# Where eight maxima stand between score pairs: regrouping one octet of an attention kernel

## The chip, the cores and the metric

The kernel runs on one core of a Trainium2 chip. The number that counts is the device time of one execution in microseconds. Three runs of the kernel before gave 2899.27, 2900.64 and 2910.23 us, so the median is 2900.64 us.

## The reference

```python
xn = layernorm(x)                                   # x: 16 x 1024 x 256, fp32
q = relu(xn @ Wq.T + bq); k = relu(keys @ Wk.T + bk); v = relu(values @ Wv.T + bv)
score = einsum('bhsd,bhtd->bhst', qh, kh) / 4       # 16 heads of 16, 1024 x 1024 per head
attn  = softmax(score)
a     = einsum('bhst,bhtd->bhsd', attn, vh)         # then a transpose and a reshape
w     = +1 or -1 by the sign of the ffn weights
out   = x + (a + xn) + clip(xn @ w.T * scale + bias, -100, 100)
```

Keys, values and the weights are shared by all 16 batch entries; only the queries differ. The softmax subtracts the maximum of each row of scores, so the kernel computes the scores twice: once to find the maxima of the rows, once for the exponentials.

## The kernel before

A batch entry is worked in two half-steps of eight heads each (`hh` 0 and 1). While one half-step's scores, exponentials and weighted sums run, the row maxima of a later half-step are computed beside them, and the dense layer, the layer norm and the query projection of the next batch entry are strewn in as "jobs". A half-step has 32 duos (`d` 0 to 31). A duo is, on TensorE:

- two score pairs (line 592): a pair is two matmuls of 51 rows by 512 columns, one in each half of the array's rows, into one of two score buffers; ScalarE then takes one exponential of 128x1024 (line 798) from it;
- one weighing (line 606): four matmuls into 32 columns each of `value_ps`, which take `probs` of the quad before and use all 128 rows of the array;
- four maxima (line 628): a maximum is one matmul of 48 rows by 512 columns in one half of the rows, into one of three ring banks; VectorE reduces the bank to one column (line 950).

Two duos hold an octet of eight maxima, places 0 to 7 of the table `OCTET`; an entry is (head of the pair, side, half of the keys). One entry is a "difference": its matmul is against `kdiff`, the difference of the two halves of the keys; ScalarE takes a Relu of it into the one buffer `excess` (line 814), and VectorE does no reduction of it. The entry (0, 0, 1) is the "joining" maximum: VectorE adds its bank to `excess` and takes the maximum of the sum in one instruction (line 926), which so serves two banks at once. Before it, VectorE's queue waits on the semaphore of the matmul and on that of the Relu (lines 945 to 947 and 925).

The ring banks go round in the order of the maxima. So a maximum may start when the bank used three maxima earlier has been read: by its reduction (`s_mx`), or, where that place was the difference, by the Relu (`s_relu`). In the same way a score pair waits for the exponential that last read its buffer (`s_probs`).

What stands where in a duo is written out in `half_step` of each engine. The table `STANDS` says how many maxima stand before and behind the weighing of an even and of an odd duo; `maxima_of` turns it into ranges. VectorE takes the maxima in the order of their numbers, ScalarE takes the difference behind the duo's exponentials. Jobs stand "between" the score pairs of a duo (query projection, transposes of the normalised rows) or "behind" the weighing (dense layer). They are in duos 2, 4, 6, 8 (dense), 11 and 13 of half-step 0 and in duos 1, 3, 7 and 9 of half-step 1. In half-step 0 VectorE also takes the layer norm's statistics (line 975) in duos 15 to 22.

Of the kernel before, what the change touches and what calls it, by code (L numbers as in the profile page):

```python
# [27 lines left out]
def attention_block(nc: bass.Bass, x, keys_t, values_t, wq_t, bq, wk_t, bk, wv_t, bv, wf_t, scale, bias, out):  # L28
# [35 lines left out]
    with ctx:  # L64
# [169 lines left out]
        def unit_of(u):  # L234

            g, a, tp = quad_of(u // GROUP)
            return 2 * g + u % 2, a, 2 * tp + u % GROUP // 2
# [24 lines left out]

        OCTET = [(1, 0, 0), (1, 1, 0), (0, 0, "difference"), (0, 1, 0), (1, 0, 1), (0, 1, 1), (0, 0, 1), (1, 1, 1)]

        STANDS = [(1, 2), (3, 2)]
        assert TILES // 8 * 8 == TILES and LEAD % 8 == 0 and sum(map(sum, STANDS)) == len(OCTET)

        def is_difference(n):  # L270
            return OCTET[n % 8][2] == "difference"

        def joins_difference(n):
            return OCTET[n % 8] == (0, 0, 1)

# [3 lines left out]

        def maxima_of(d):  # L280

            before, behind = STANDS[d % 2]
            n = LEAD + d // 2 * 8 + d % 2 * sum(STANDS[0])
            return range(n, n + before), range(n + before, n + before + behind)

        def reductions(n):

# [32 lines left out]
        def eased(hh, n):  # L320

            return hh * DIFFS + differences(n) + MORE

        def made(hh, n):

            return hh * REDS + reductions(n) - MORE

        def duo_job(hh, some, d):

            return JOBS[hh][JOB_DUOS[hh].index(d)] if some and d in JOB_DUOS[hh] else None  # L330

        def plan(hh, some, rows_duo):

            duos, tile, bank = [], hh * (UNITS + len(JOBS[0])), 0
            for d in range(DUOS):
                at = {}
                job = duo_job(hh, some, d)
                for what in ("first", "between", "second", "behind"):
                    if {"between": job and job[0] != "dense", "behind": job and job[0] == "dense"}.get(what, True):
                        at[what] = tile % 2  # L340
                        tile += 1
                for n in itertools.chain(*maxima_of(d)):
                    at[n] = bank % RING
                    bank += 1
                if d == rows_duo:
                    at["rows"] = bank % RING
                    bank += 1
                duos.append(at)
            assert bank % RING == 0
            return duos  # L350

        def place(b, hh, n):

            if n >= TILES:
                if hh == 1 and isinstance(b, int) and b == NB - 1:
                    return None
                b, hh, n = (b, 1, n - TILES) if hh == 0 else (b + 1, 0, n - TILES)
            g, st = divmod(n // 8, NST)
            i, other, th = OCTET[n % 8]
            return b, hh, g ^ other, 2 * g + i, st, th  # L360
# [195 lines left out]
        def _(pe):  # L556
# [12 lines left out]
            def next_batch():  # L569
                for held in (users, tile_users):  # L570
                    for n, (s, per, k, shift) in held.items():
                        held[n] = (s, per, k, shift - 1)

            def bank(b, n, s, per, k, shift=0):
                taken_over(users, b, n, (s, per, k, shift))
                return ring[n]

            def tile(b, n, s, per, k, shift=0):

                taken_over(tile_users, b, n, (s, per, k, shift))  # L580
                return value_ps if n is None else score_ps[n]

            def scores(b, hh, att, u, to):

                pair, a, tc = unit_of(u)
                ab, ah = att
                if u == 0:
                    pe.wait_ge(s_rows[ah], (ab + 1) * ROWS)
                ps = tile(b, to, s_probs, 2 * UNITS, (hh - 1) * UNITS + u + 1)
                for side in range(SIDES):  # L590
                    rows = slice(side * SIDE, side * SIDE + KM)
                    mm = pe.matmul(ps[:, side * BANK:(side + 1) * BANK],  # L592
                                   kstack[rows, ah * PAIRS + pair, tc * P:(tc + 1) * P],
                                   qstack[ah][rows, pair, a * BANK:(a + 1) * BANK], start=True, stop=True)
                mm.then_inc(s_scores, 1)

            def weigh(b, hh, q, c):

                g, a, tp = quad_of(q)
                if c == 0:  # L600
                    pe.wait_ge(s_probs, b * 2 * UNITS + hh * UNITS + GROUP * (q + 1))
                    if tp == 0:
                        wait(pe, s_taken, b * 8 + hh * 4 + q // 4)
                for h4 in range(GROUP):
                    side, j = h4 // 2, h4 % 2
                    mm = pe.matmul(value_ps[h4 * 32:(h4 + 1) * 32, :],  # L606
                                   vones[:, 2 * tp + c, hh * HALF + side * PAIRS + 2 * g + j, :, :],
                                   probs[:, q % 2 * GROUP + c * 2 + j, side * BANK:(side + 1) * BANK],
                                   start=(tp == 0 and c == 0), stop=(tp == NTC // 2 - 1 and c == 1))
                if c == 1:  # L610
                    mm.then_inc(s_pv, 1)

            def maxima(b, hh, n, at):

                where = place(b, hh, n)
                if where is None:
                    return
                nb, nh, side, pair, st, th = where
                if n % (TILES // 2) == 0:
                    pe.wait_ge(s_load[nh][pair // 2], nb * LOADS + LOADS)  # L620
                rows = slice(side * SIDE, side * SIDE + KS)
                if is_difference(n):
                    ps = bank(b, at[n], s_relu, 2 * DIFFS, eased(hh, n))
                    keys = kdiff[rows, nh, :]
                else:
                    ps = bank(b, at[n], s_mx, 2 * REDS, made(hh, n))
                    keys = kstack[rows, nh * PAIRS + pair, th * BANK:(th + 1) * BANK]
                pe.matmul(ps[:, :], qstack[nh][rows, pair, st * P:(st + 1) * P], keys,  # L628
                          start=True, stop=True).then_inc(s_mm, 1)

            def turn_maxima(b, hh, to):
                pe.wait_ge(s_ms, b * 2 + hh + 1)
                ps = bank(b, to, s_mrow, 2, hh + 1)

                for part in range(QUARTER // P):
                    for quarter in range(QUARTERS):
                        mm = pe.matmul(ps[quarter * 32:(quarter + 1) * 32, part * P:(part + 1) * P],  # L637
                                       mcols[:, quarter * (QUARTER // P) + part, :], identb[:, :], start=True, stop=True)
                mm.then_inc(s_mT, 1)
# [121 lines left out]
            def half_step(b, hh, now, att, last, prep, ahead):  # L761
                if hh == 0:
                    next_batch()
                some = ahead or (now and hh == 0)
                for d, at in enumerate(plan(hh, some, ROWS_DUO)):
                    job = duo_job(hh, some, d)
                    before, behind = maxima_of(d)
                    if att:
                        scores(b, hh, att, 2 * d, at["first"])
                    if "between" in at:  # L770
                        do_job(b, hh, *job, at["between"])
                    if att:
                        scores(b, hh, att, 2 * d + 1, at["second"])
                    if now:
                        for n in before:
                            maxima(b, hh, n, at)
                    if last if d < 2 else att:
                        weigh(*(last if d < 2 else att), (d // 2 - 1) % QUADS, d % 2)
                    if "behind" in at:
                        do_job(b, hh, *job, at["behind"])  # L780
                    if now:
                        for n in behind:
                            maxima(b, hh, n, at)
                        if d == ROWS_DUO:
                            turn_maxima(b, hh, at["rows"])

            run(pe, half_step)


        @block.scalar  # L790
        def _(act):
# [15 lines left out]
            def take_difference(b, hh, n, at):  # L807
                if place(b, hh, n) is None:
                    return

                before = n - OCTET.index((0, 0, "difference")) - len(OCTET) + OCTET.index((0, 0, 1))
                wait(act, s_mx, b * 2 * REDS + made(hh, before))
# [479 lines left out]
```

## Time and profile before

| | |
|---|---|
| median of three runs | 2900.64 us |
| the profiled execution | 2900.54 us, span 2898.7 us |
| TensorE (PE) busy | 2809.6 us (97%) |
| VectorE (DVE) busy | 2341.8 us (81%) |
| ScalarE (ACT) busy | 2439.8 us (84%) |
| GpSimd (POOL) busy | 938.2 us (32%) |
| chain that ended last | PE 73%, issue 11%, DVE 7%, ACT 3% |

A matmul's end is modelled, so the 97% of PE count waits inside a stream of matmuls as busy; what PE really does is read from the starts of its instructions. PEld rows are loads of weights: a load that waits for a semaphore shows by its start when the wait was over. The granted TensorE clock is 0.9 or more of full speed from the third of the 40 slices on.

### The profile page before, as it was taken

To read this page: it belongs to the slowest core of one execution; us is meant where nothing else is said; L and a number is where in the kernel's file an instruction comes from. 1 tells how busy PE (TensorE), PEld (TensorE's weight loads), DVE (VectorE), ACT (ScalarE), POOL (GpSimd) and SP (SyncE) were. 2 spreads that over 40 slices of the span, in tenths; PEclk is the share of its full clock that TensorE was granted. 3 is DMA by queue.
4 is the path that set the end of the run, shared out by engine and by line. 5 is a ranking of instruction groups with operands and counts; after the bars stand their busy time and mean duration, and the time that the engine had idled before them with its cause. 6 is when DMAs were issued, how large, how long until landed. Compare 5 with 4: busy or idle time off the path is not lost.

```text
span 2898.7 us, 61156 instructions
## 1 busy us (share of the span) xinstructions
PE 2809.6 (97%) x17860; PEld 1195.3 (41%) x17860; DVE 2341.8 (81%) x4578; ACT 2439.8 (84%) x2955; POOL 938.2 (32%) x845
## 2 busy tenths in 40 slices
PE   8899999999999999999999999999999999999996
PEld 4444444444444434444444444444444444444331
DVE  6788888888888888888888888888888888888840
ACT  4788888888888888888888888888888888888896
POOL 4304333242343314433242342414333242343001
PEclk8599999999999999999999999999999999999998
DMA  7111111121211111111111211121111121211111
GB/s 140 58 38 55 64 62 35 61 65 58 64 62 50 46 65 58 64 60 37 61 64 58 64 59 49 50 68 54 64 62 35 61 65 57 64 62 36 46 54 38
DMA packets 78637, 167.75 MB, mean 58 GB/s; under 512 B 28547, under 2 KB 32646, under 8 KB 76326
## 3 DMA queue, kind: packets, MB, share of 16 engines
q1 hardware_dynamic: 78374, 164.19, 18.8%
q8 instruction: 172, 2.82, 0.4%
q14 instruction: 91, 0.75, 0.1%
HBM read 36.71 MB, written 17.83 MB: 19 GB/s over the span
## 4 chain that ended last, share of the span: by engine, by line
PE 73%; issue 11%; DVE 7%; ACT 3%; POOL 1%; DVEq 0%; SPq 0%; DMA 0%; ACTq 0%; POOLq 0%
PE value_ps L606 27%; PE ring L628 24%; PE score_ps L592 16%; DVE mx L950 6%; ACT probs L798 3%; PE score_ps L657 1%; PE score_ps L672 1%; PE score_ps L674 1%; PE score_ps L659 1%; PE score_ps L661 1%; POOL fin L1088 1%; DVE stats L975 1%; DVE excess L926 0%; DVEq L945 0%; PE ring L637 0%
## 5 line engine op out<-in xcount | busy, mean ns | idle before, releaser
L798 ACT ACTIVATE probs<-score_ps 128x1024 f32<-128x1024 f32 x2048 | 1996.6, 1027 | 301.0 <-PE score_ps L592 292.6
L950 DVE TENSOR_REDUCE mx<-ring 128x1 f32<-128x512 f32 x2940 | 1894.0, 684 | 348.0 <-PE ring L628 335.3
L628 PE MATMUL ring<-kstack,qstack 48*128 48x512 f32 x3430 | 1125.0, 464 | 11.1 <-DVE mx L950 4.5
L606 PE MATMUL value_ps<-probs,vones 128*32 128x512 f32 x8192 | 1093.3, 606 | 0.8 <-ACT probs L798 0.3
L628 PEld LDWEIGHTS ring<-kstack,qstack 48*128 48x128 f32 x3430 | 525.5, 184 | 948.3 <-DVE mx L950 891.8
L592 PE MATMUL score_ps<-qstack,kstack 51*128 51x512 f32 x4096 | 827.0, 426 | 24.3 <-ACT probs L798 15.5
L592 PEld LDWEIGHTS score_ps<-qstack,kstack 51*128 51x128 f32 x4096 | 414.1, 186 | 262.6 <-ACT probs L798 222.2
L1088 POOL TENSOR_TENSOR dense<-dense,affine 128x512 f32<-128x512 f32 x128 | 164.1, 1282 | 869.6 <-ACT dense L848 868.2
L926 DVE CUSTOM_DVE_ANT_0 excess<-ring,excess 128x512 f32<-128x512 f32 x534 | 369.2, 691 | 78.0 <-PE ring L628 49.9
L814 ACT ACTIVATE excess<-ring 128x512 f32<-128x512 f32 x490 | 293.9, 600 | 7.6 <-PE ring L628 4.4
L606 PEld LDWEIGHTS value_ps<-probs,vones 128*32 128x32 f32 x8192 | 161.5, 108 | 288.3 <-issue 276.6
L628 PE MATMUL ring<-kdiff,qstack 48*128 48x512 f32 x490 | 243.7, 497 | 0.1
L1088 POOL TENSOR_TENSOR fin<-fin 128x1024 f32<-128x1024 f32 x32 | 76.2, 2382 | 428.2 <-DMA fin<-recip 428.1
L1088 POOL TENSOR_TENSOR varp<-meanvar,const 128x8 f32<-128x8 f32 x16 | 3.2, 201 | 500.3 <-DVE meanvar L978 500.3
L1088 POOL TENSOR_TENSOR fin<-base_cur,fin 128x1024 f32<-128x1024 f32 x32 | 93.3, 2917 | 3.7 <-POOL fin L1088 2.3
L982 DVE RECIPROCAL sums<-sums 128x64 f32<-128x64 f32 x32 | 17.4, 543 | 94.7 <-DMA sums<-fin 94.7
L628 PEld LDWEIGHTS ring<-kdiff,qstack 48*128 48x128 f32 x490 | 89.8, 183 | 0.8 <-DVE mx L950 0.5
L805 ACT ACTIVATE taken<-value_ps 128x512 f32<-128x512 f32 x128 | 77.1, 602 | 12.8 <-PE value_ps L606 12.6
L1088 POOL TENSOR_TENSOR xnT_high<-proj,const 128x1024 fp32r<-128x1024 f32 x30 | 56.9, 1897 | 92.9 <-ACT proj L833 92.9
L1088 POOL TENSOR_TENSOR xin<-xin,xn 128x1024 f32<-128x1024 f32 x32 | 76.0, 2377 | 28.6 <-DVE affine L1048 28.6
L1088 POOL TENSOR_TENSOR base_new<-xin,dense 128x512 f32<-128x512 f32 x64 | 82.2, 1285 | 2.6
L1088 POOL TENSOR_TENSOR parts<-proj,parts 128x512 fp32r<-128x512 f32 x62 | 79.5, 1282 | 4.9
(93 smaller groups left out, 1437.0 us busy)
## 6 DMA issues: line engine op xcount, KB each, us to landing
qstack<-parts SPq DMA_DIRECT2D x768, 64.0 KB, 2.5
fin<-taken SPq DMA_DIRECT2D x256, 128.0 KB, 2.9
xin<-x SPq DMA_DIRECT2D x16, 1024.0 KB, 4.9
base_cur<-base_new SPq DMA_DIRECT2D x16, 1024.0 KB, 5.4
fin<-recip SPq DMA_DIRECT2D x32, 512.0 KB
out<-fin SPq DMA_DIRECT2D x32, 512.0 KB, 2.6
qstack<-proj SPq DMA_DIRECT2D x256, 12.0 KB
kstack<-base_cur SPq DMA_DIRECT2D x16, 128.0 KB, 6.2
```

Source lines behind the costliest of these rows:

```text
L592: mm = pe.matmul(ps[:, side * BANK:(side + 1) * BANK], kstack[rows, ah * PAIRS + pair, tc * P:(tc + 1) * P], qstack[ah][rows, pair, a * BA ...
L606: mm = pe.matmul(value_ps[h4 * 32:(h4 + 1) * 32, :], vones[:, 2 * tp + c, hh * HALF + side * PAIRS + 2 * g + j, :, :], probs[:, q % 2 * GR ...
L628: pe.matmul(ps[:, :], qstack[nh][rows, pair, st * P:(st + 1) * P], keys, start=True, stop=True).then_inc(s_mm, 1)
L657: pe.matmul(ps[:, 0:BANK], wq_high[:, ic, cols], xnT_high[:, k, ic, :], start=(ic == 0), stop=False)
L659: pe.matmul(ps[:, 0:BANK], wq_high[:, ic, cols], xnT_low[:, k, ic, :], start=False, stop=False)
L661: mm = pe.matmul(ps[:, 0:BANK], wq_low[:, ic, cols], xnT_high[:, k, ic, :], start=False, stop=(ic == IC - 1))
L798: nc.scalar.activation(probs[:, q % 2 * GROUP + u % GROUP, :], score_ps[src][:, :], ACT.Exp, scale=EXP_SCALE).then_inc(s_probs, 1)
L805: nc.scalar.activation(taken[:, a % 2, :], value_ps[:, :], ACT.Copy).then_inc(s_taken, 1)
L814: nc.scalar.activation(excess[:, :], ring[at[n]][:, :], ACT.Relu).then_inc(s_relu, 1)
L926: nc.vector.tensor_tensor_reduce(out=over, in0=second, in1=over, op0=ALU.add, op1=ALU.max, scale=1.0, scalar=LOWEST, accum_out=most).then_ ...
L950: nc.vector.tensor_reduce(most, src[:, :], AX.X, ALU.max).then_inc(s_mx, 1)
L1088: return nc.gpsimd.tensor_tensor(dst, in0, in1, op)
```

## The change

The maxima are put in another order and stand at other places. The joining maximum, which was place 6 with the difference at place 2, is now place 5 with the difference at place 3. An even duo has two maxima between its score pairs, none before the weighing and two behind; an odd duo has one between the pairs, two before the weighing and one behind.

```diff
-        OCTET = [(1, 0, 0), (1, 1, 0), (0, 0, "difference"), (0, 1, 0), (1, 0, 1), (0, 1, 1), (0, 0, 1), (1, 1, 1)]
-        STANDS = [(1, 2), (3, 2)]
+        OCTET = [(1, 0, 0), (1, 1, 0), (0, 1, 0), (0, 0, "difference"), (1, 0, 1), (0, 0, 1), (0, 1, 1), (1, 1, 1)]
+        STANDS = [(2, 0, 2), (1, 2, 1)]
...
-            before, behind = STANDS[d % 2]
             n = LEAD + d // 2 * 8 + d % 2 * sum(STANDS[0])
-            return range(n, n + before), range(n + before, n + before + behind)
+            ends = [n + k for k in itertools.accumulate(STANDS[d % 2], initial=0)]
+            return [range(*ends[k:k + 2]) for k in range(3)]
...
-                    before, behind = maxima_of(d)
+                    between, before, behind = maxima_of(d)
                     if att:
                         scores(b, hh, att, 2 * d, at["first"])
+                    if now:
+                        for n in between:
+                            maxima(b, hh, n, at)
                     if "between" in at:
                         do_job(b, hh, *job, at["between"])
```

On TensorE, from the weighing of an even duo (L606) to that of the odd duo behind it, in an octet without jobs. `ring0` to `ring2` are the three banks, `kdiff` marks the difference, `score_ps` a score pair. Before:

```order
L606 MATMUL value_ps<-probs,vones 32x512 x4
L628 MATMUL ring0<-kstack,qstack1 128x512
L628 MATMUL ring1<-kdiff,qstack1 128x512
L592 MATMUL score_ps0<-qstack0,kstack 128x512 x2
L592 MATMUL score_ps1<-qstack0,kstack 128x512 x2
L628 MATMUL ring2<-kstack,qstack1 128x512
L628 MATMUL ring0<-kstack,qstack1 128x512
L628 MATMUL ring1<-kstack,qstack1 128x512
L606 MATMUL value_ps<-probs,vones 32x512 x4
```

On TensorE, the same stretch in the changed kernel:

```order
L606 MATMUL value_ps<-probs,vones 32x512 x4
L628 MATMUL ring0<-kstack,qstack1 128x512
L628 MATMUL ring1<-kdiff,qstack1 128x512
L592 MATMUL score_ps0<-qstack0,kstack 128x512 x2
L628 MATMUL ring2<-kstack,qstack1 128x512
L592 MATMUL score_ps1<-qstack0,kstack 128x512 x2
L628 MATMUL ring0<-kstack,qstack1 128x512
L628 MATMUL ring1<-kstack,qstack1 128x512
L606 MATMUL value_ps<-probs,vones 32x512 x4
```

One maximum (place 3 before, place 4 now) has moved in front of the second score pair. The two that use `ring0` and `ring1` again still stand right before the weighing; the first of them is now the joining maximum.

On TensorE, from the weighing of an odd duo to that of the next even duo. Before (places 6 and 7, two score pairs, place 0):

```order
L606 MATMUL value_ps<-probs,vones 32x512 x4
L628 MATMUL ring2<-kstack,qstack1 128x512
L628 MATMUL ring0<-kstack,qstack1 128x512
L592 MATMUL score_ps0<-qstack0,kstack 128x512 x2
L592 MATMUL score_ps1<-qstack0,kstack 128x512 x2
L628 MATMUL ring1<-kstack,qstack1 128x512
L606 MATMUL value_ps<-probs,vones 32x512 x4
```

On TensorE, the same stretch in the changed kernel (place 7, a score pair, places 0 and 1, a score pair):

```order
L606 MATMUL value_ps<-probs,vones 32x512 x4
L628 MATMUL ring2<-kstack,qstack1 128x512
L592 MATMUL score_ps0<-qstack0,kstack 128x512 x2
L628 MATMUL ring0<-kstack,qstack1 128x512
L628 MATMUL ring1<-kstack,qstack1 128x512
L592 MATMUL score_ps1<-qstack0,kstack 128x512 x2
L606 MATMUL value_ps<-probs,vones 32x512 x4
```

Here the last two maxima before the weighing use the banks of the joining maximum and of the one behind it, and a score pair stands behind them.

## Rows read from the trace of the kernel before

**Rows 1.** The page's span and its busy times by engine.

```profile
span 2898.7 us, 61156 instructions
...
PE 2809.6 (97%) x17860; PEld 1195.3 (41%) x17860; DVE 2341.8 (81%) x4578; ACT 2439.8 (84%) x2955; POOL 938.2 (32%) x845
```

**Rows 2.** Stretches from joining maximum to joining maximum: length, then each engine's busy time.

```profile
1432.83:1438.86 6.03, 6.01 (x42) 2.90 (x40) 4.48 (x9) 4.85 (x6) 2.57 (x2) 1.00 0.28 71
1474.96:1480.12 5.16, 5.09 (x35) 2.02 (x33) 4.94 (x11) 4.86 (x6) 0.00 (x0) 1.00 0.25 92
...
1506.17:1511.08 4.91, 4.91 (x34) 1.87 (x33) 4.46 (x9) 4.34 (x6) 4.22 (x13) 1.00 0.00 0
```

**Rows 3.** The page's group of differences on ScalarE: count, busy, mean ns.

```profile
L814 ACT ACTIVATE excess<-ring 128x512 f32<-128x512 f32 x490 | 293.9, 600 | 7.6 <-PE ring L628 4.4
```

**Rows 4.** Timeline of TensorE and its weight loads, one octet: start, length, instruction.

```profile
1507.51 0.50 PE L628 MATMUL ring<-kstack,qstack 48*128 48x512 f32 x1
...
1507.86 0.41 PE L592 MATMUL score_ps<-qstack,kstack 51*128 51x512 f32 x2
...
1508.16 0.19 PEld L592 LDWEIGHTS score_ps<-qstack,kstack 51*128 51x128 f32 x2 [0.34 <-ACT probs L798]
...
1508.50 0.40 PE L628 MATMUL ring<-kstack,qstack 48*128 48x512 f32 x1
...
1508.80 0.18 PEld L628 LDWEIGHTS ring<-kstack,qstack 48*128 48x128 f32 x1 [0.33 <-DVE mx L950]
...
1508.88 0.49 PE L628 MATMUL ring<-kstack,qstack 48*128 48x512 f32 x1
1509.31 0.62 PE L606 MATMUL value_ps<-probs,vones 128*32 128x512 f32 x1
...
1510.30 0.50 PE L628 MATMUL ring<-kstack,qstack 48*128 48x512 f32 x1
...
1510.64 0.40 PE L592 MATMUL score_ps<-qstack,kstack 51*128 51x512 f32 x2
...
1510.88 0.41 PE L592 MATMUL score_ps<-qstack,kstack 51*128 51x512 f32 x2
1511.11 0.40 PE L628 MATMUL ring<-kstack,qstack 48*128 48x512 f32 x1
1511.43 0.62 PE L606 MATMUL value_ps<-probs,vones 128*32 128x512 f32 x1
...
1512.43 0.49 PE L628 MATMUL ring<-kstack,qstack 48*128 48x512 f32 x1
```

**Rows 5.** Timeline of VectorE in the same octet.

```profile
1506.17 0.69 DVE L926 CUSTOM_DVE_ANT_0 excess<-ring,excess 128x512 f32<-128x512 f32 x1 [0.23 <-PE ring L628]
...
1506.79 0.69 DVE L950 TENSOR_REDUCE mx<-ring 128x1 f32<-128x512 f32 x1
...
1508.05 0.69 DVE L950 TENSOR_REDUCE mx<-ring 128x1 f32<-128x512 f32 x1
...
1511.08 0.69 DVE L926 CUSTOM_DVE_ANT_0 excess<-ring,excess 128x512 f32<-128x512 f32 x1 [0.26 <-PE ring L628]
```

**Rows 6.** Timeline of ScalarE in the same octet.

```profile
1506.17 1.02 ACT L798 ACTIVATE probs<-score_ps 128x1024 f32<-128x1024 f32 x1 [0.61 <-PE score_ps L592]
...
1508.09 0.60 ACT L814 ACTIVATE excess<-ring 128x512 f32<-128x512 f32 x1
```

**Rows 7.** Timeline of TensorE in an octet with a job between the pairs.

```profile
1523.95 0.40 PE L592 MATMUL score_ps<-qstack,kstack 51*128 51x512 f32 x2
...
1524.35 0.14 PEld L649 LDWEIGHTS score_ps<-ident,xn 128*128 128x128 f32 x1 [0.44 <-ACT probs L798]
...
1525.76 0.50 PE L592 MATMUL score_ps<-qstack,kstack 51*128 51x512 f32 x2 [0.31 <-ACT probs L798]
...
1526.64 0.63 PE L606 MATMUL value_ps<-probs,vones 128*32 128x512 f32 x3
...
1529.00 0.62 PE L606 MATMUL value_ps<-probs,vones 128*32 128x512 f32 x1
```

## What was predicted

> **What bounds the kernel now.** I read the page first: PE stands at 97% of the span, DVE at 81% and ACT at 84% [rows 1]. Then I cut the run at the joining maxima: an octet without a job takes 4.91 us, in which DVE works 4.46 and ACT 4.34 us [rows 2]. No engine but PE is full, and PE's 97% is modelled, so I went to the starts of single instructions in one such octet.
>
> They close into a loop [rows 4, 5]. Place 1's matmul starts at 1507.51, behind the even duo's weighing. Its reduction starts 0.54 later, at 1508.05, and ends 0.69 later, at 1508.74. Place 4 uses that bank again: its weights load at 1508.80, 0.06 behind. From there the weighing starts 0.50 later (1509.31), place 6 another 1.00 (1510.30), the score pairs 0.34 and 0.24 (1510.64, 1510.88), place 0 0.23 (1511.11), the next weighing 0.32 (1511.43), and place 1 again 1.00 later (1512.43). 0.54 + 0.69 + 0.06 + 0.50 + 1.00 + 0.34 + 0.24 + 0.23 + 0.32 + 1.00 = 4.92 us: the loop is the octet. So PE's order sets the period, with one stop in it for VectorE. ACT is not in it: it stands idle 0.61 us until the first pair of the octet is there [rows 6].
>
> Beside it runs a second loop with room to spare. The joining matmul starts at 1510.30 and is 0.50 long; the join starts at 1511.08, 0.28 behind its end, and the reduction behind it 0.62 after that (1506.17 to 1506.79) [rows 4, 5]. The banks of these two are wanted by places 1 and 2, which stand behind the next weighing of 1.00 us, and that covers the wait.
>
> **The change, part by part.** No instruction is added or removed. Per octet the PE still has four score pairs, two weighings, and maxima in five slots (a pair in opposite halves of the rows is one slot): before 0 / 1+2 / 3+4 / 5 / 6+7, now 0+1 / 2+3 / 4 / 5+6 / 7. So PE's pure work is the same, and only waits can move the time.
>
> *From even to odd weighing.* Place 2 now stands where place 1 stood and place 5 where place 4 stood, three places apart again. The stop is the same: 0.54 + 0.69 + 0.06 from place 2's matmul to place 5's weights, then 0.50 to the weighing. Place 4 in front of the second pair fills time in which PE would wait. Place 6 waits for the Relu, as place 5 did: it starts 0.58 behind the difference and lasts 0.60 [rows 4, 6], 1.18 in all, less than the 1.29 at which place 5 can start. The second pair of the odd duo was held by an exponential (0.30 behind the first pair against 0.24 for an unheld one [rows 4]); it now comes a slot later and is not held, but place 5's stop stands behind it. I cost this half at 0: what hides the gain is that stop, and if it were not there 0.06 an octet would be won.
>
> *From odd to even weighing.* Here the cover goes. Places 0 and 1 now stand between the score pairs, before the weighing. They want the banks of places 5 (the join) and 6 of the octet before. Counted from the start of place 5's weight load:
>
> - PE comes to them at 0.50 (weighing) + 1.00 (place 7) + 0.34 (first pair) + 0.24 = 2.08 us.
> - Place 6's bank is free at 0.49 (place 5's matmul after a stop, as that of 1508.88) + 0.28 (start of the join) + 0.62 (reduction of place 6 behind it) + 0.69 (its length) + 0.06 = 2.14 us, and a matmul whose weights had to wait streams about 0.10 later than one that had not: the lengths are 0.49 and 0.40 [rows 4]. That makes 2.24.
>
> So place 1 is 0.16 us late. Queued behind it on PE are the second score pair, the weighing and all that follows; place 0 is not late, since the join's own bank is free by 0.49 + 0.28 + 0.69 + 0.06 = 1.52. The loop through the join is now the long one: 0.69 + 0.06 + 0.34 (to the second pair, as from 1508.16 to 1508.50 behind a stop) + 0.32 + 1.00 + 0.54 + 0.69 + 0.06 + 0.49 + 0.28 + 0.62 = 5.09 us against 4.92. Rows are rounded to 0.01 us and eleven terms are summed; I take 0.15 us for each plain octet. The bounds: nothing, if the score pair's other half can use the time, up to 0.20 if DVE's idle time adds to it. The nearest row, a wait of the same kind in the same stream (1508.80), shows the whole loss, so I stay near the upper one.
>
> The Trainium skill (TensorE: Matmul & The Clock Gate, "Step-by-step: what each phase is for") says that matmuls stay in program order and only weight loads are pulled ahead, where the row groups do not conflict or go to a background buffer. That agrees with a late maximum holding the weighing. It would also let place 1's load run early, so that 0.06 instead of 0.16 is lost and the sum below gives 2914 us (0.05 for each plain octet); the trace differs: the load at 1508.80 itself starts behind the reduction's end.
>
> *Octets with other work.* Two half-steps have 32 octets: 4 with a dense job behind the weighing, 6 with a job between the pairs, 4 with most of the statistics, 18 plain. A dense job lengthens the octet (6.03 [rows 2]) but stands before place 2, so the same loop gets longer by the job on both sides: also 0.15. With a job between the pairs, place 5 comes late enough to need no stop. Before, the second pair at 1525.76 was followed by three maxima and the weighing at 1526.64, 0.88 behind, and the next weighing 2.36 later [rows 7]. Now two maxima stand there (0.34 + 0.32 = 0.66, so 0.22 won), but place 4 stands before the job, whose weights loaded 0.40 behind the first pair and now at 0.23 + 0.32 = 0.55 (0.15 lost). The way from place 5 through the join to the next weighing is 0.40 + 0.28 + 0.62 + 0.69 + 0.06 + 0.66 = 2.71, which is 2.39 from the weighing, against 2.36. In all 0.04 us are won. With statistics DVE is nearly the bound already (4.94 of 5.16 [rows 2]) and the longer loop hides beneath it: 0.
>
> *Sum.* Maxima run in 490 octets [rows 3]. 22/32 of them, 337, by 0.15 us are 50.5 us; 6/32, 92, by -0.04 are -3.7. The profiled execution took 2900.54 us with a span of 2898.7, 0.1 off the median of 2900.64. 2900.6 + 46.8 = 2947 us, 1.6% slower. The start, the last half-step without maxima, DMA and GpSimd are untouched.
>
> **The rivals.** *Every octet pays* (chance 0.17): if the jobs' octets lose at the join as the plain ones do, 490 x 0.15 = 74 us, 2974 us. For it: the wait of 2.39 is there in them too. Against it: they have one maximum less behind the job.
>
> *No change* (0.16): the lateness of 0.16 rests on the 0.28 us that VectorE needs from the joining matmul's end to the join. If its queue runs through those waits while place 4's reduction works, the join follows in 0.06 and place 1 is late by nothing; 0.54 to 1.29 remain as they were: 2901 us, within 10. Against it: the matmul of place 5 ends behind that reduction's pace, as place 6's did before, and the 0.23 and 0.26 of idle time stood there too [rows 5].
>
> *Faster* (0.12): the held second pair was what kept place 4 back, not the reduction. Then 0.06 to 0.07 is won in each of 337 octets, 24 us: 2877 us. It decides if place 1 is late by less than 0.06. For it: place 3 (1508.50) and the reduction both end near 1508.74, so the trace cannot part them there. Against it: the load at 1508.80 is put down to DVE.
>
> That the change does not do what it says is no rival here: the places stand as told.
>
> **How the numbers follow.** The forecast, 2947 us, has 0.55; its own range is 2922 to 2965 (0.08 to 0.20 us for 337 octets). Less than 0.5% (14.5 us) a measurement of this kernel cannot tell from no change. Faster by more: the 0.12 less its smaller part, 0.11. Within: the no-change case and a corner of the forecast, 0.17. Slower: 0.72. The range reaches from 2896 to 2982: it leaves out the faster case and the far end of the first rival.
>
> **What would show it.** The plain octet's length from join to join: 5.07 us or so against 4.91. Before the even duo's weighing, the weight load of place 1 should start 0.06 behind the end of the second reduction after the join's start, and be put down to DVE; the first score pair should be on time and ACT's idle time before it grow. DVE should stand idle before place 2's reduction and before the join. Octets with jobs between should keep their length. It is wrong if the load of place 1 starts with that of place 0, or if place 5's load is not behind place 2's reduction.

## The result: 2949.72 us, 1.65% slower

Four runs of the changed kernel have a median of 2949.72 us (2946.14 to 2953.24), against 2901.67 us before; the ratio is 1.0165, with a 95% interval of 1.0152 to 1.0178. The forecast was 2947 us.

The page of the changed kernel (it answers to [rows 1]): the instructions are the same in number, the shares of PE and ACT too. DVE's share has fallen, since the span has grown by 50 us and DVE works 11 us less in it.

```profile
span 2949.1 us, 61156 instructions
...
PE 2860.1 (97%) x17860; PEld 1153.4 (39%) x17860; DVE 2330.9 (79%) x4578; ACT 2466.9 (84%) x2955; POOL 937.2 (32%) x845
```

Stretches from joining maximum to joining maximum in the changed kernel, columns as in [rows 2]: one with a dense job and two plain ones.

```profile
1453.57:1459.80 6.23, 6.21 (x44) 2.86 (x40) 4.43 (x9) 5.36 (x9) 1.28 (x1) 1.00 0.32 95
1533.00:1538.09 5.09, 5.00 (x36) 1.89 (x32) 4.44 (x9) 4.38 (x7) 4.10 (x8) 1.00 0.01 3
1583.77:1588.84 5.07, 5.00 (x36) 1.90 (x32) 4.44 (x9) 4.36 (x7) 0.00 (x0) 1.00 0.29 101
```

A plain octet takes 5.07 us where it took 4.91. VectorE and ScalarE work as long in it as before (4.44 and 4.36 us against 4.46 and 4.34). The timeline around the join that ends the first of the two (1538.09), with PE's weight loads and matmuls, VectorE and ScalarE, answers to [rows 4, 5, 6]; the next octet's job, a transpose, comes behind these rows:

```profile
1537.31 0.18 PEld L628 LDWEIGHTS ring<-kstack,qstack 48*128 48x128 f32 x1 [0.52 <-DVE mx L953]
...
1538.09 0.69 DVE L929 CUSTOM_DVE_ANT_0 excess<-ring,excess 128x512 f32<-128x512 f32 x1 [0.24 <-PE ring L628]
...
1538.70 0.69 DVE L953 TENSOR_REDUCE mx<-ring 128x1 f32<-128x512 f32 x1
...
1538.81 0.18 PEld L628 LDWEIGHTS ring<-kstack,qstack 48*128 48x128 f32 x1 [0.84 <-DVE mx L929]
...
1538.92 0.19 PEld L628 LDWEIGHTS ring<-kstack,qstack 48*128 48x128 f32 x1
...
1539.44 0.18 PEld L628 LDWEIGHTS ring<-kstack,qstack 48*128 48x128 f32 x1 [0.33 <-DVE mx L953]
...
1539.59 1.02 ACT L801 ACTIVATE probs<-score_ps 128x1024 f32<-128x1024 f32 x1 [0.56 <-PE score_ps L592]
...
1540.10 0.11 PEld L606 LDWEIGHTS value_ps<-probs,vones 128*32 128x32 f32 x1 [0.36 <-issue]
...
1541.10 0.49 PE L628 MATMUL ring<-kstack,qstack 48*128 48x512 f32 x1
...
1541.63 0.69 DVE L953 TENSOR_REDUCE mx<-ring 128x1 f32<-128x512 f32 x1 [0.40 <-PE ring L628]
```

Place 5's weights load at 1537.31, the join starts 0.78 later (the forecast was 0.49 + 0.28), the reduction of place 6 0.61 after that, and it ends at 1539.39. Place 7 (1538.81) is loaded when the weighing is over and place 0 (1538.92) ahead of its turn; no reduction holds them. Place 1's load comes at 1539.44, 0.05 behind the reduction's end, put down to DVE, and 2.13 behind place 5's load; the forecast was 2.14. The weighing follows 0.66 later, place 2 another 1.00, its reduction 0.53. The long loop runs through the join, as drawn.

### The profile page after: what moved, and what is told of

Read it like the earlier page. It is cut to its first block, busy times and chain, and to the rows that moved or that the text cites. A ratio compares the mean times of both kernels' runs of the same rounds, so it can differ in the third digit from the quotient of the medians.

```text
span 2949.1 us, 61156 instructions
## 1 busy us (share of the span) xinstructions
PE 2860.1 (97%) x17860; PEld 1153.4 (39%) x17860; DVE 2330.9 (79%) x4578; ACT 2466.9 (84%) x2955; POOL 937.2 (32%) x845
## 3 DMA queue, kind: packets, MB, share of 16 engines
q8 instruction: 172, 2.82, 0.4%
## 4 chain that ended last, share of the span: by engine, by line
PE 75%; issue 10%; DVE 9%; POOL 1%; ACT 1%; DVEq 0%; POOLq 0%; ACTq 0%
PE value_ps L606 30%; PE ring L628 29%; PE score_ps L592 10%; DVE mx L953 8%; PE score_ps L672 1%; PE score_ps L657 1%; ACT probs L801 1%; PE score_ps L674 1%; PE score_ps L659 1%; PE score_ps L661 1%; POOL fin L1091 1%; DVE stats L978 0%; DVE excess L929 0%; POOL parts L1091 0%; PE score_ps L649 0%
## 5 line engine op out<-in xcount | busy, mean ns | idle before, releaser
L628 PE MATMUL ring<-kstack,qstack 48*128 48x512 f32 x3430 | 1273.8, 463 | 34.6 <-DVE mx L953 5.4
L592 PE MATMUL score_ps<-qstack,kstack 51*128 51x512 f32 x4096 | 1153.4, 435 | 9.7 <-ACT probs L801 5.5
L606 PE MATMUL value_ps<-probs,vones 128*32 128x512 f32 x8192 | 1094.6, 606 | 0.8 <-ACT probs L801 0.3
L628 PEld LDWEIGHTS ring<-kstack,qstack 48*128 48x128 f32 x3430 | 550.0, 185 | 1178.7 <-DVE mx L953 764.2
L592 PEld LDWEIGHTS score_ps<-qstack,kstack 51*128 51x128 f32 x4096 | 486.2, 186 | 103.6 <-ACT probs L801 79.0
L606 PEld LDWEIGHTS value_ps<-probs,vones 128*32 128x32 f32 x8192 | 162.1, 108 | 325.2 <-issue 323.6
```

Source lines behind the costliest of these rows:

```text
L592: mm = pe.matmul(ps[:, side * BANK:(side + 1) * BANK], kstack[rows, ah * PAIRS + pair, tc * P:(tc + 1) * P], qstack[ah][rows, pair, a * BA ...
L606: mm = pe.matmul(value_ps[h4 * 32:(h4 + 1) * 32, :], vones[:, 2 * tp + c, hh * HALF + side * PAIRS + 2 * g + j, :, :], probs[:, q % 2 * GR ...
```

## The experiments

Each ratio is to the kernel before, timed beside the run. The kernel before stood at 2897.6 to 2901.7 us beside the ten runs, so rows are best compared by their ratios.

| run | places 5, 6 | score pairs | us | ratio [95%] |
|---|---|---|---|---|
| the change | join, plain | both duos apart | 2949.72 | 1.0165 [1.0152, 1.0178] |
| e1 | plain, join | both apart | 2871.29 | 0.9899 [0.9883, 0.9916] |
| e2 | join, plain | odd apart, even together | 2868.23 | 0.9889 [0.9873, 0.9906] |
| e3 | order of before | both apart | 2892.45 | 0.9969 [0.9959, 0.9980] |
| e4 | as e1, difference at 2 | both apart | 2858.97 | 0.9860 [0.9843, 0.9876] |
| e5 | as e2, difference at 2 | odd apart | 2850.99 | 0.9827 [0.9810, 0.9843] |
| e6 | the change + fill | both apart | 2982.19 | 1.0277 [1.0260, 1.0294] |
| e7 | e1 + fill | both apart | 2871.62 | 0.9902 [0.9885, 0.9918] |
| e8 | order of before | odd apart | 2888.01 | 0.9964 [0.9950, 0.9978] |
| e9 | join, plain | both together | 2879.81 | 0.9940 [0.9923, 0.9957] |

**e1, the join one place later.**

```diff
-  (1, 0, 1), (0, 0, 1), (0, 1, 1), (1, 1, 1)]
+  (1, 0, 1), (0, 1, 1), (0, 0, 1), (1, 1, 1)]
```

> The changed kernel with places 5 and 6 exchanged: the joining maximum stands second before the odd duo's weighing, three behind its difference, and all stands stay spread. Theory (the loop through the join and the reduction behind it into place 1 of the next octet): place 1 now wants the join's own bank. From place 5's weight load: 0.49 matmul + 0.04 to its reduction + 0.60 to the join behind it + 0.69 + 0.06 = 1.88 us, and 0.10 for the late stream = 1.98, against 2.08 at which TensorE comes there. So place 1 is not late, the plain octet is 4.92 us and the kernel 2902 us (2888 to 2912). Rival A (what costs is that the score pairs stand apart): 2949 us as the changed kernel. Rival B (what costs is that the join stands closer to its difference, 2 instead of 4): between, about 2925, since it is 3 now.

Measured: 2871 us. Exchanging two neighbours gives back 78 us, 0.160 us for each of 490 octets, and the pairs are as far apart as in the change. Rivals A and B fall. The octet in e1, the same rows:

```profile
1529.73 0.18 PEld L628 LDWEIGHTS ring<-kstack,qstack 48*128 48x128 f32 x1 [0.46 <-DVE mx L953]
...
1530.26 0.69 DVE L953 TENSOR_REDUCE mx<-ring 128x1 f32<-128x512 f32 x1
1530.87 0.68 DVE L929 CUSTOM_DVE_ANT_0 excess<-ring,excess 128x512 f32<-128x512 f32 x1
1531.47 0.08 DVE L929 DVE_READ_ACCUMULATOR2_ANT mx<- 128x1 f32 x1
...
1531.61 0.18 PEld L628 LDWEIGHTS ring<-kstack,qstack 48*128 48x128 f32 x1
...
1532.35 0.11 PEld L606 LDWEIGHTS value_ps<-probs,vones 128*32 128x32 f32 x2 [0.36 <-issue]
```

Place 1 loads 1.88 behind place 5, the figure in the expectation, and the weighing stands 2.62 behind it; in the change that was 2.79. The join now follows a reduction after 0.61 with no idle time before it. The page's group of joins shows that for the whole run; first the changed kernel, the numbers behind the bar being busy time, mean, and idle time before it:

```profile
L929 DVE CUSTOM_DVE_ANT_0 excess<-ring,excess 128x512 f32<-128x512 f32 x534 | 368.9, 691 | 233.5 <-PE ring L628 213.7
```

and e1:

```profile
L929 DVE CUSTOM_DVE_ANT_0 excess<-ring,excess 128x512 f32<-128x512 f32 x534 | 364.0, 682 | 16.5 <-issue 5.5
```

The expected time was missed by 31 us: e1 is faster than the kernel before. That gain was foreseen nowhere; e8 and e9 look for its source.

**e2, the even duo's pairs together.**

```diff
-        STANDS = [(2, 0, 2), (1, 2, 1)]
+        STANDS = [(0, 2, 2), (1, 2, 1)]
```

> The changed kernel with the even duo's two maxima behind the second score pair, before the weighing, instead of between the pairs; order of the maxima, and so the join two behind its difference, as in the changed kernel. Theory: TensorE comes to place 1 one slot later, 2.08 + 0.24 = 2.32 us behind place 5's weight load against the 2.24 at which place 1 could stream unhindered; not late, plain octet 4.92 us, kernel 2902 us (2890 to 2915). Rival A (pairs apart): the even duo's pairs are together again, the odd one's are not: half the loss, about 2925. Rival B (join too close to its difference): 2949 us.

Measured: 2868 us. The join stays two behind its difference, which therefore costs nothing. Place 1 waits for the same reduction as in the change, but stands a slot later. Its octet:

```profile
1528.00 0.26 PEld L628 LDWEIGHTS ring<-kstack,qstack 48*128 48x128 f32 x2 [0.44 <-DVE mx L953]
...
1528.78 0.69 DVE L929 CUSTOM_DVE_ANT_0 excess<-ring,excess 128x512 f32<-128x512 f32 x1 [0.23 <-PE ring L628]
1529.39 0.69 DVE L953 TENSOR_REDUCE mx<-ring 128x1 f32<-128x512 f32 x1
...
1530.13 0.18 PEld L628 LDWEIGHTS ring<-kstack,qstack 48*128 48x128 f32 x1
...
1530.62 0.11 PEld L606 LDWEIGHTS value_ps<-probs,vones 128*32 128x32 f32 x1 [0.31 <-issue]
```

The load of place 1 is again 2.13 behind place 5's, and the weighing is 2.62 behind it: the wait is there to the hundredth, and costs nothing, because the score pair that was queued behind it now runs during it: TensorE comes to place 1 only after that pair.

**e3, the pairs apart in the order of before.**

```diff
-  (0, 1, 0), (0, 0, "difference"), (1, 0, 1), (0, 0, 1), (0, 1, 1), (1, 1, 1)]
-        STANDS = [(2, 0, 2), (1, 2, 1)]
+  (0, 0, "difference"), (0, 1, 0), (1, 0, 1), (0, 1, 1), (0, 0, 1), (1, 1, 1)]
+        STANDS = [(1, 0, 2), (1, 2, 2)]
```

> The kernel before with only the score pairs moved apart: its own order of maxima (difference 2, join 6 and behind the odd weighing), place 0 between the even duo's pairs, place 3 between the odd duo's. Theory: place 0 wants the bank of place 5, places 1 and 2 stand behind the weighing as before, so nothing new is late: 4.91 us, kernel 2901 us; the odd duo's second pair is no longer held by an exponential, which stays hidden behind place 4's stop, so at most 5 to 10 us are won. Rival A (pairs apart cost): 2949 us, or 2925 if only one of the two places counts. Rival B predicts 2901 as well.

Measured: 2892 us, 0.3% faster than before, as the theory had it. Pairs that stand apart do not cost.

**e4, the difference first behind the weighing**, on e1.

```diff
-  (0, 1, 0), (0, 0, "difference"), (1, 0, 1), (0, 1, 1), (0, 0, 1), (1, 1, 1)]
+  (0, 0, "difference"), (0, 1, 0), (1, 0, 1), (0, 1, 1), (0, 0, 1), (1, 1, 1)]
```

> As the exchange of places 5 and 6, and with places 2 and 3 exchanged as well: the difference is the first maximum behind the even weighing. Theory: the loop left is first maximum behind the weighing, its reader, the bank's next user, weighing. Through a reduction it is 0.54 + 0.69 + 0.06 = 1.29 us to the next user's weights, through the Relu 0.58 + 0.60 + 0.06 = 1.24, and the second user then starts at 1.32 instead of 1.37: 0.05 us less an octet, 4.87 us, kernel 2877 us (2865 to 2890). If that stop is not what bounds the octet once the join is out of the way, nothing is won: 2902.

Measured: 2859 us, 12 less than e1 (25 expected, from the wrong base of 2902). The rows of e4, weight loads of PE and the Relu:

```profile
1527.37 0.18 PEld L628 LDWEIGHTS ring<-kdiff,qstack 48*128 48x128 f32 x1 [0.84 <-DVE mx L953]
1527.91 0.60 ACT L817 ACTIVATE excess<-ring 128x512 f32<-128x512 f32 x1
1528.56 0.31 PEld L628 LDWEIGHTS ring<-kstack,qstack 48*128 48x128 f32 x2 [0.35 <-ACT excess L817]
```

The next user of the bank loads 1.19 behind the difference and is put down to ACT; through the reduction it was 1.29. The second user's load ends at 1528.87, so it started at 1528.69, 1.32 behind, as expected. The plain octet is 4.86 us. The stop behind the even weighing is what bounds the octet once the join is out of the way.

**e6 and e7, one more fill behind the join**, in the change and in e1.

```diff
                     join(src[:, :], excess[:, :], most)
+                    nc.vector.memset(pad[:, :], 0.0)      # 128 x 128, read by nobody
```

> The changed kernel with one more instruction on VectorE in each octet, a fill of 128x128 numbers that nobody reads, between the join and the reduction of place 6. Its length stands in no row; a statistic over 256 columns puts the next reduction 0.33 us off, so an estimate of half of that is 0.17 us. Theory: it lies on the loop join, reduction of place 6, place 1, so every octet gets longer by its whole length: 490 x 0.17 = 83 us, 3033 us (3000 to 3050); the plain octet goes from 5.07 to 5.07 plus what the trace shows between join and reduction beyond 0.62. Rival (spread pairs cost, VectorE is idle 0.8 us in the octet anyway): no change, 2949 us.

> The same additional fill behind the join in the kernel with places 5 and 6 exchanged. Theory: there place 1 waits for the join itself and the fill stands behind it; VectorE waits for place 2 about 0.5 us later, which swallows the fill: plain octet unchanged, kernel 2871 us, at most 10 more from the octets with statistics, where VectorE is busy. Rival (VectorE's own length of work bounds the octet): as much longer as the changed kernel with the fill.

Measured: 2982 us for the change with the fill, 33 us more; 2872 us for e1 with it, no more than without. The same instruction on the same engine costs where the join is followed by the reduction that place 1 waits for, and nothing where the join itself is what place 1 waits for. The size was expected wrongly (83 us). In e6's timeline of VectorE

```profile
1545.09 0.69 DVE L930 CUSTOM_DVE_ANT_0 excess<-ring,excess 128x512 f32<-128x512 f32 x1
...
1545.77 0.17 DVE L953 MEMSET pad<- 128x128 f32 x1
1545.85 0.63 DVE L955 TENSOR_REDUCE mx<-ring 128x1 f32<-128x512 f32 x1
```

the reduction starts 0.76 behind the join instead of 0.61, but lasts 0.63 us instead of 0.69, so it ends 1.39 behind the join's start instead of 1.30, some 0.08 later. The plain octet is 5.15 us, 0.08 more than 5.07: the loop takes the delay one for one.

**e8 and e9, where the 30 us come from.** e8 moves place 3 of the kernel before between the odd pairs and nothing else; e9 has the order of the change with no maximum between pairs.

```diff
# e8, on the order of before (its difference at 2, its join at 6)
+        STANDS = [(0, 1, 2), (1, 2, 2)]
# e9, on the order of the change
+        STANDS = [(0, 2, 2), (0, 3, 1)]
```

> The kernel before with one maximum moved: place 3 stands between the odd duo's score pairs instead of before its weighing; all else (order, difference 2, join 6, place 0 before the even weighing) as before. The prediction cost this move at nothing, since place 4's stop hides it. If that holds everywhere, 2901 us. If it wins in the octets in which no stop stands behind the second pair (jobs between the pairs: two maxima wait behind the job instead of three), up to 0.3 us in 92 octets, 2875 to 2895; the run with both pairs apart gave 2892, so about 2892.

> The changed kernel's order (join as place 5, two behind its difference), with all score pairs together: two maxima before the even weighing, three before the odd one, one behind it. It differs from the run with the even pairs together (2868 us) only in place 4, which stands behind the second pair here. If the gain of 33 us of that run against the kernel before comes from place 4's stand, this is 2892 to 2901 us. If it comes from the regrouping (the join before the odd weighing, one instead of two maxima behind that weighing), this is 2868 to 2878 us. In both cases place 1 is not late and the plain octet no longer than 4.92 us; the theory that a join two behind its difference costs gives 2949.

Measured: 2888 and 2880 us. Both causes exist. Regrouping without spreading wins 0.60% (e9, some 18 us), and place 4 in front of the second odd pair another 0.5% (e9 to e2). The lengths of octets, worked out from the starts of the joining maxima in the five traces, as means in us over the 14 turns of the loop, show where. A turn is 32 octets; the last row but two is the octet that holds the jump back to the loop's start. Some octets stand in no row but count in the sums of the half-steps:

```
                               before   change     e1      e2      e9
plain (8 octets)                 4.91     5.07     4.90    4.91    4.91
dense job (4)                    6.07     6.21     6.05    6.05    6.07
projection, half-step 0 (2)      6.42     6.52     6.31    6.32    6.41
transposes, half-step 1 (2)      6.22     6.16     5.96    5.96    6.32
projection, half-step 1 (2)      6.38     6.54     6.45    6.47    6.53
right behind such jobs (3)       5.06     5.07     4.83    4.84    4.82
statistics alone (2)             5.16     5.08     5.11    4.92    4.92
at the loop's own turn (1)       5.52     5.08     4.91    4.92    4.94
half-step 0, 16 octets          89.34    90.67    88.44   87.95   88.53
half-step 1, 16 octets          84.43    86.15    83.23   83.33   83.68
```

Place 4's stand (e9 to e2) pays where a job stands between the pairs. The regrouping (before to e9) pays behind those jobs, in the octets with statistics and at the loop's turn, and loses with the jobs of half-step 1.

The turn can be read from the chain of work that ended last. In the kernel before, where the loop goes round:

```profile
1253.06 0.43 PE ring L628 x2
1253.48 0.34 issue
1253.82 0.74 PE score_ps L592 x4
```

and at the same place when the loop ends:

```profile
2641.52 0.42 PE ring L628 x2
2641.95 0.61 PE score_ps L592 x4
```

The profile names no other engine for the 0.34 us. Right before them TensorE's own queue takes the loop's jump (line 370). It lasts 0.34 to 0.39 us in the 13 octets in which the loop goes round, and these octets take 5.52 to 5.63 us; it lasts 0.09 us in the one in which the loop ends, and that octet takes 4.89. In the kernel before, two maxima stand behind the last weighing, and the jump begins 0.1 to 0.2 us behind the start of the first of them, when the weighing is over. In e3 and e8, which have two there as well, it begins 0.1 us ahead of that start, and the octet takes 5.30 us in the mean. With one maximum there (e9) it begins 0.5 us ahead, during the weighing, which covers it: the octet takes 4.94.

**e5, the best of it**: e2 with the difference first behind the weighing.

```diff
-  (0, 1, 0), (0, 0, "difference"), (1, 0, 1), (0, 0, 1), (0, 1, 1), (1, 1, 1)]
-        STANDS = [(2, 0, 2), (1, 2, 1)]
+  (0, 0, "difference"), (0, 1, 0), (1, 0, 1), (0, 0, 1), (0, 1, 1), (1, 1, 1)]
+        STANDS = [(0, 2, 2), (1, 2, 1)]
```

> The two gains together: the even duo's pairs stand together with both maxima behind them, and the difference is the first maximum behind the even weighing, with the join as place 5. Theory: place 1 is not late (2.32 us against 2.24), as in the run with the pairs together (2868 us), and the stop behind the weighing goes through the Relu, 0.05 us shorter in each of 490 octets, less in those with statistics: 2868 - 15 to 25 = 2843 to 2853 us. If the two share one gain, 2859 us as the run with the Relu first.

Measured: 2851 us, 0.9827 of the kernel before and 99 us less than the change. It beats both.

## Why the prediction was right, and where its terms were not

**The loop.** Right, place by place: every interval of the row of sums is in the trace within 0.02 us, the plain octet came out at 5.07 us, and e1, e2, e6 and e7 each move it the way the loop says. The waiting join (0.28 us from the matmul's end) is what makes the difference between the change and e1: when it has nothing to wait for it follows the reduction before it without idle time, as the rival of no change supposed. That condition does not hold in the change, where place 5's matmul itself is late. Two of the signs to look for did not come: ScalarE's idle time before the first pair did not grow (0.56 us in the row above, 0.61 in [rows 6]), and the octets with a job between the pairs did not keep their length, but grew by 0.07 us in the mean (6.34 to 6.41).

**How many octets pay.** Wrong. The forecast was 0.15 us in 337 octets, nothing with statistics, and a small gain where a job stands between the pairs. Change against e2, which differ in the stands of two maxima alone, is 2.72 us (90.67 - 87.95) and 2.82 us (86.15 - 83.33) a half-step of 16 octets. Of the 32 octets of a turn 30 pay 0.15 to 0.24 us. Two pay nothing: one with statistics, in which VectorE is busy throughout in the kernel before (5.52 of the 5.52 us from 1485.28 to 1490.80), and the one with the second projection of half-step 1. So the rival "every octet pays" was nearly right about the wait: 80 us, not 50.

**What the other moves bring.** Wrong. "I cost this half at 0" holds in the plain octets (4.90 to 4.91 in before, e1, e2 and e9), not in the others. Place 4 in front of the second odd pair and the new grouping are worth some 32 us (e2 against before). That is 2.5 us a turn: 1.2 in the octets with a job between the pairs and right behind them, 0.6 at the loop's own turn, 0.5 in two octets with statistics. The prediction saw the saving behind a job (0.22 us) and took it off again with the job's later start; it saw no gain with statistics and did not look at the loop's turn.

**The sum.** +80 and -32 give 48 us; the forecast was +50.5 and -3.7. The time agrees because two terms were too small by about the same amount. That agreement was luck. Kind by kind, the change against before in a turn of 32 octets, forecast and measured: dense jobs 0.60 and 0.57 us, jobs between the pairs -0.24 and +0.41, the four octets with statistics (the eighth to the eleventh) 0 and 0.02, the other eighteen 2.70 and 2.04; together 3.06 and 3.04. The wide range (2896 to 2982) would have held either mistake alone, the forecast's own range (2922 to 2965) neither.

**The rivals.** "Faster" is refuted as a mechanism in the plain octet: with the held pair freed and place 1 on time (e1, e2) it is 4.90 and 4.91 us, as before. The argument for it had a row read loosely: place 3's matmul runs from 1508.50 to 1508.90 [rows 4]; 1508.74 is, at the spacing of 0.24 us, when the next could start. The rule of the Trainium skill (TensorE: Matmul & The Clock Gate, "Step-by-step: what each phase is for"), that only weight loads are pulled ahead and matmuls keep their order, agrees with e2, in which the same wait is free once the score pair stands in front of it. A load pulled ahead of its wait is not seen here: place 1's comes at 1539.44, behind the reduction's end.

**Open.** Two octets of half-step 1 grew by over 0.5 us in the change, from 4.91 to 5.45 and from 5.10 to 5.67. They are long in e2 as well (5.29 and 5.44), so most of that does not come from place 1's wait; what it comes from is not shown. In the change the first has the join 0.65 behind the end of its matmul instead of 0.28, and what VectorE's queue does there is not shown either. Why the second projection of half-step 1 pays nothing, and why the jobs of half-step 1 lose by the regrouping (6.22 to 6.32 and 6.38 to 6.53 in e9), was not tried.

## What to carry to other kernels

Where buffers go round in order, ask for each instruction which slow reader it waits for and what on its own queue stands behind it: the same wait was worth 80 us with a score pair behind it and nothing with that pair in front. Price a wait in the loop that closes through it, by the sum of its rows, and compare with the time at which the engine comes there: here 0.16 us late cost 0.16 us an octet, and an engine that comes 0.08 us after the bank is ready (e2, by the figures of its expectation) loses nothing. Then price it for every kind of iteration, the one with the loop's jump too, not for the plain one: a right sum can hide two wrong terms.

## What the runs showed of the hardware

VectorE's instructions overlap in part: a fill of 165 ns between two others put the end of the second off by 0.08 us only (e6). A join whose inputs are ready starts 0.61 us behind the start of the reduction before it, like any reduction; one that waits for its matmul starts 0.28 us behind that matmul's end, where a reduction needs about 0.04 (1508.05 against 1507.51 + 0.50 in [rows 4, 5] and the prediction). On TensorE's queue the loop's jump takes 0.34 to 0.39 us, and 0.09 where the loop ends (the kernel before); where it begins during a weighing of 1.00 us it costs nothing that shows (e9).
